# Flamingo block on one core: scores led by three units and softmax maxima turned into the bank of the weights products

**Profile.** The page is one execution under the profiler, slowest core; times in us unless marked ns, Lnnn a source line. Parts: engine busy times, 40 slices in busy tenths (PEclk is TensorE's granted clock), DMA queues, the critical chain, the costliest instruction groups (busy, mean ns, idle before and its releaser), DMA issues.

```text
span 521.9 us, 7851 instructions
## 1 busy us (share of the span) xinstructions
PE 491.2 (94%) x2663; PEld 355.3 (68%) x2663; DVE 340.2 (65%) x542; ACT 252.6 (48%) x457; POOL 233.3 (45%) x245
## 2 busy tenths in 40 slices
PE   4999988999999999989999999999999999999994
PEld 4865564665656656555567888888888888888883
DVE  6777885978898789897615267643776347543224
ACT  1176766877887888877742223222232222322220
POOL 6647444937565665522304531445225251261222
PEclk9998998999999999997999999999999999999998
DMA  6866767898988868871303020131001200021002
GB/s 169 164 170 176 209 156 217 213 236 219 252 241 210 223 179 234 230 202 61 100 27 122 0 82 0 40 121 47 33 0 60 100 0 0 0 90 73 1 0 84
DMA packets 39698, 61.85 MB, mean 119 GB/s; under 512 B 4640, under 2 KB 24688, under 8 KB 39152
## 3 DMA queue, kind: packets, MB, share of 16 engines
q1 hardware_dynamic: 38240, 59.58, 41.7%
q10 hardware_dynamic: 1424, 1.84, 1.6%
HBM read 35.40 MB, written 17.04 MB: 100 GB/s over the span
## 4 chain that ended last, share of the span: by engine, by line
PE 68%; DVE 19%; DMA 7%; issue 2%; SPq 2%; ACT 1%; POOL 0%; DVEq 0%; ACTq 0%; POOLq 0%
PE gu_ps L1270 29%; PE acc_ps L1292 16%; DVE negmax L717 13%; PE o_ps L1112 7%; PE t_ps L1098 6%; DMA q_st<-m_rows 6%; PE s_ps L1081 5%; PE gu_ps L1283 2%; DVE stats L701 2%; PE tr_ps L1087 1%; DVE attn L730 1%; SPq L354 1%; PE tr_ps L1120 1%; DMA q_st<-qt_parts 1%; DVE low_table L740 1%
## 5 line engine op out<-in xcount | busy, mean ns | idle before, releaser
L934 ACT ACTIVATE probs<-t_ps 128x512 f32<-128x512 f32 x256 | 147.8, 597 | 38.1 <-PE t_ps L1098 25.8
L717 DVE TENSOR_REDUCE negmax<-s_ps 128x4 f32<-128x1024 f32 x128 | 150.3, 1216 | 6.6 <-PE s_ps L1081 3.3
L1270 PE MATMUL gu_ps<-xt_hi,w_sb 128*128 128x512 f32 x328 | 129.7, 395 | 0.4 <-DVE hid L862 0.4
L1270 PE MATMUL gu_ps<-xt_lo,w_sb 128*128 128x512 f32 x328 | 129.5, 395 | 0.0
L656 POOL TENSOR_TENSOR hid_lo<-hid,hid_hi 128x512 fp32r<-128x512 f32 x44 | 57.1, 1297 | 138.2 <-ACT hid_hi L1032 120.0
L1098 PE MATMUL t_ps<-q_st,keys 68*128 68x512 f32 x256 | 109.3, 445 | 8.7 <-DMA q_st<-m_rows 6.8
L857 DVE SCALAR_TENSOR_TENSOR silu<-th,gu_ps 128x512 f32<-128x512 f32 x44 | 30.2, 687 | 99.5 <-ACT th L1024 99.5
L1081 PE MATMUL s_ps<-keys,q_st 65*128 65x256 f32 x512 | 83.3, 285 | 1.4 <-DMA q_st<-qt_parts 0.6
L1081 PEld LDWEIGHTS s_ps<-keys,q_st 65*128 65x128 f32 x512 | 78.3, 190 | 8.2 <-DVE negmax L717 2.5
L1024 ACT ACTIVATE th<-gu_ps,half_gs 128x512 f32<-128x512 f32 x44 | 30.2, 687 | 101.4 <-PE gu_ps L1270 88.8
L1270 PEld LDWEIGHTS gu_ps<-xt_hi,w_sb 128*128 128x128 f32 x328 | 61.6, 188 | 16.2 <-issue 0.8
(11 more groups left out here) (83 smaller groups left out, 452.2 us busy)
## 6 DMA issues: line engine op xcount, KB each, us to landing
q_st<-qt_parts SPq DMA_DIRECT2D x120, 128.0 KB, 4.4
w_scratch<-weights SPq DMA_DIRECT2D x16, 528.0 KB, 4.8
w_sb<-w_scratch SPq DMA_DIRECT2D x16, 528.0 KB, 5.5
x_scratch<-x_ring SPq DMA_DIRECT2D x8, 512.0 KB, 3.4
c_res<-x_scratch SPq DMA_DIRECT2D x4, 1024.0 KB, 5.2
out<-y_sb SPq DMA_DIRECT2D x16, 256.0 KB, 2.0
x_ring<-x SPq DMA_DIRECT2D x7, 512.0 KB, 5.6
k_raw<-ctx_t SPq DMA_DIRECT2D x28, 128.0 KB, 2.9
```

The source lines that it names most:

```text
L717: dve.tensor_reduce(negmax[u % 2][:, 4 * t:4 * t + 4], s_ps[t % 2][:, :, :], AX.X, ALU.max, negate=True).then_inc(max_done, 1)
L934: act.activation(probs[n % PSLOTS][:, :], t_ps[j % 2][:, :], ACT.Exp, scale=RSCALE).then_inc(exp_done, 1)
L1270: mm = pe.matmul(gu_ps[slot][:, half, :], as_kind(w[:, k, i * P:(i + 1) * P]), as_kind(part[:, k, :]), start=(k == 0 and part is xt_hi), s ...
```

**Starting point.**

| | before |
|---|---|
| time, median of 3 | 524.11 us |
| profiled execution: its own time | 523.68 us |
| profiled execution: span | 521.9 us |
| mean granted TensorE clock | 0.982 |
| TensorE matmul busy | 491.2 us (94%) |
| VectorE busy | 340.2 us (65%) |
| ScalarE busy | 252.6 us (48%) |
| chain that ended last | TensorE 68%, VectorE 19%, DMA 7% |

**Reference program.**

```python
# x (8, 256, 512), ctx (8, 256, 128); 32 query heads, 8 key/value heads, head width 16
x = x + tanh(g_xattn) * attention(layernorm(x), ctx, ctx)      # softmax(q k^T / 4) v, grouped heads
x = x + tanh(g_ffn) * ffn(layernorm(x))                        # 512 -> 1408 -> 512, ternary weights
# ffn: silu(x gate_w^T * gate_s) * (x up_w^T * up_s), then down_w^T * down_s
```

**Modification.** The number of units by which scores lead becomes three: steps 6, 9, 10 and 13 score one extra tile each, ahead of their weights products. From step 13 on the maxima of unit u + 2 are turned after the outputs of unit u - 1, into `o_ps` in place of `tr_ps`; VectorE splits them after its divisions; SyncE issues the rows' transfer last in its step. The next weights products wait until those rows are split. In steps 1 to 3 the transfer of the rows is issued ahead of the queries'.

```diff
 HEAD = 2
+GROWING = (6, 9, 10, 13)
+GROWN = GROWING[-1]
 
 def scored_in(u):
-    first = PAIRS * (u + HEAD)
-    return [divmod(n, PAIRS) for n in range(first, min(first + PAIRS, PAIRS * UNITS * B))]
+    first = PAIRS * (u + HEAD) + sum(v < u for v in GROWING)
+    last = PAIRS * (u + HEAD + 1) + sum(v <= u for v in GROWING)
+    return [divmod(n, PAIRS) for n in range(first, min(last, PAIRS * UNITS * B))]
 
 # SyncE
+                if 0 < u < UNITS:
+                    place_maxima(u + 1)
                 if u + 4 < ALL:
                     pass_q(u + 4)
-                if 0 < u < ALL - 1:
+                if UNITS <= u <= GROWN:
                     place_maxima(u + 1)
...
+            def place_ahead(u):               # called after step (and next_x) of every unit from batch 1 on
+                if GROWN <= u < ALL - 2:
+                    place_maxima(u + 2)
 
 # VectorE
-                turned_maxima = tr_ps[0:UH * ST, 0:P]
+                turned_maxima = (tr_ps if u <= GROWN + 1 else o_ps)[0:UH * ST, 0:P]
...
+                extra, scored = scored[:-PAIRS], scored[-PAIRS:]
...
-                if u + 1 < ALL:
+                for v, t in extra:
+                    maxima(v, t)
+                if u <= GROWN:
                     maxima_rows(u + 1)
                 for v, t in scored[0:2]:
                     maxima(v, t)
...
                     divide(u - 1, (k - 1) % UNITS, 1)
+                if GROWN <= u < ALL - 2:
+                    maxima_rows(u + 2)
 
 # TensorE
-            def turn_maxima(u):
+            def turn_maxima(u, into):
                 pe.wait_ge(max_done, PAIRS * (u + 1))
-                pe.transpose(tr_ps[0:UH * ST, 0:P], negmax[u % 2][:, :], ident[:, :]).then_inc(m_turned, 1)
+                pe.transpose(into[0:UH * ST, 0:P], negmax[u % 2][:, :], ident[:, :]).then_inc(m_turned, 1)
 ...
                     if reused:
                         pe.wait_ge(o_copied, u)
+                    if GROWN <= u < ALL - 2:
+                        pe.wait_ge(m_copied, u + 3)
...
                 shifted(b, k, 1, started)
+                for v, t in extra:
+                    scores(v, t)
                 if started:
                     for tt in range(TT):
                         weigh(*before, tt, u > 1)
-                    if early < ALL:
-                        ...            # waits for the last reader of tr_ps: now turned_free()
-                        turn_maxima(early)
+                    if u <= GROWN:
+                        turned_free()
+                        turn_maxima(early, tr_ps)
...
                 if started:
-                    if early < ALL:
+                    if u <= GROWN:
                         pe.wait_ge(m_copied, early + 1)
                     else:
-                        pe.wait_ge(o_normed, u - 1)
+                        turned_free()
                     turn_output(u - 1)
+                    if GROWN <= u < ALL - 2:
+                        turn_maxima(u + 2, o_ps)
```

More of the change, by code:

```diff
@@ L458, in _ @@
                     next_x(b, k)
+                    place_ahead(UNITS * b + k)
             for k in range(UNITS):
                 step(NORMS - 1, k, False, False)
+                place_ahead(UNITS * (NORMS - 1) + k)
             for b in (NORMS, LAST):
@@ L1157, in _ @@
                     pe.wait_ge(qt_lo_done, 1)
-                    turn_maxima(0)
+                    turn_maxima(0, tr_ps)
                 keep_busy(BUSY)
@@ L1173, in step, with turned_free @@
                 scored = scored_in(u)
+                extra, scored = scored[:-PAIRS], scored[-PAIRS:]
                 early = u + 1
+                def turned_free():
+                    if u == 1:
+                        pe.wait_ge(qt_copied, 2)
+                    elif k == 3 and norming:
+                        pe.wait_ge(qt_copied, 2 * (b + 1) + 1)
+                    elif k == 0 and not last:
+                        pe.wait_ge(qt_copied, 2 * b + 2)
+                    else:
+                        pe.wait_ge(o_normed, u - 1)
                 before = (b, k - 1) if k else (b - 1, UNITS - 1)
```

**Effect.** New time over old: 1.0107, so slower.

The changed kernel took 527.63 us, median of 4 runs (526.56 to 532.39), against 524.12 us for the kernel before (4 runs, 520.1 to 528.58). The ratio is 1.0107, with a 95% interval of 1.0054 to 1.016: slower by about 1%.

The account below looks back on a forecast made before the run. TensorE and VectorE were taken to bound the attention part in turn. Gains of 2 + 1 + 3.5 + 1 less 2.5 made 5 us off 524.1 us; forecast 519.2 us, range 513.5 to 525.0 us.

Parts of the forecast that it names:

- rows a unit ahead after unit 13: Attention steps after unit 13: VectorE's 0.66 us a step before the row copy and the wait for the rows' DMA should go.
- Four extra tiles cost 2.5 us: Four steps on the way: one extra score and one maximum of 1.2 us each; some hides in slack, 2.5 us doesn't.
- 2 us from steps set by VectorE: Attention steps: about 11 of the VectorE kind give 0.2 us each, 2 us, as the wait for turned maxima goes.
- 1 us from short waits: Before two other attention steps: short waits for the rows' DMA go, giving 1 us.
- 3.5 us at the half-clock products near the end: Step at 234.84 us: no 1.73 us wait for rows, weights products in 1.92 not 3.64 us; 3.5 us if clock keeps up.
- 1 us from a step without scores: End of the attention part: the step without scores comes one sooner and gives about 1 us.
- The rival of the prediction: Attention part: queries' landing takes 0.6 us in each of 16 steps, nothing won at 234.84; 530 us; slower by over 1%: 0.12.

**Why the prediction was wrong.**

Forecast were 519.2 us (513.5 to 525.0) and a gain of 5 us; measured were 527.63 us and a loss of 1% (ratio 1.0107). In what follows "products n" are the weights products of step n.

**The cause.** Two lines on SyncE made the kernel slower than before: in steps 1 to 3 they issue the transfer of the maxima's rows ahead of the queries'. The gain that should have stood against them had been used up by the four extra tiles of scores, through their place ahead of the weights products. With the old order of SyncE put back, and nothing else changed, the kernel took 1.003 of the time before (0.9999 to 1.0061) and not 1.0107 (1.0054 to 1.016): about 4 us, between intervals that just touch. With the extra tiles also moved behind the weights products it took 0.9913 (0.9871 to 0.9955): about 6 us more. What is left is a gain of some 4.5 us, near the 5 us of the forecast. So the order turned a tie into a loss, and the place of the tiles had turned a gain into a tie; by these ratios the second is no smaller than the first. The tiles behind the products under the new order were not run.

**The failed step: the sum had no term for SyncE's order.** The prediction went from "rows a unit ahead after unit 13" straight to the gains, and put the new order of steps 1 to 3 at nothing without giving a reason. Those two lines alone, in the kernel before, made it slower by 1.65% (1.0126 to 1.0204, 529.24 against 521.21 us). In the changed kernel's trace products 6 started at 79.4 us and not at 70.8 us; some of these 8.6 us came back by products 8, which followed 15.0 us later and not 17.9 us, because a wait for rows and its half-clock stretch at 79 us were gone. The rows of unit 5 were split by 61.53 us and issued at 64.04 us, since the queue still held the queries that had waited behind the rows before; TensorE stood 3.21 us for them and then ran its products in 3.64 us. The new order in steps 2 and 3 alone showed that wait (2.79 us) and cost 0.57% (0.16% to 0.98%). In step 1 alone it showed TensorE at 1.2 GHz from 44 to 54 us in the profile, but no cost on the mean of its ten runs (524.1 against 523.7 us), which fell into two groups 7 us apart; its price is not settled. Together the two parts cost more than the two apart, and how they join stays open.

**"Four extra tiles cost 2.5 us": mis-sized, and for the wrong reason.** The prediction priced VectorE's extra maximum, 1.2 us each. Three of the four tiles fall between products 8 and 14. That part took 44.2 us before, 49.0 us in the changed kernel, 50.8 us with SyncE's old order put back, and 45.3 us with the tiles and their maxima also moved behind the weights products, with the same number of maxima. So most of what they cost is the place: ahead of the products TensorE waited 1.16 and 0.79 us for a score buffer and then ran the products at about half its clock (3.16 and 3.64 us against 1.92 us). Behind them it waited for score buffers as long in sum (2.8 against 2.9 us over the attention part) but in shorter pieces, and the clock stayed at 1.00 from 98 to 140 us. Whether it is TensorE's tile or VectorE's maximum that has to move is not shown, as both were moved at once.

**"2 us from steps set by VectorE, 1 us from short waits": right in mechanism, and near in size.** Products 14 to 27 took 91.2 us in place of 93.6 us, 2.5 us by the unrounded times, at 7.0 us a step; VectorE's wait ahead of the split went to 0.0 us. The lead without the turning two units ahead did not do it (94.3 us).

**"3.5 us at the half-clock products near the end, 1 us from a step without scores": too much.** The forecast took the low clock there for the price of the wait ahead of it. The wait for the rows went (1.73 us before), but the products of the step before it now ran in 3.61 us, with no wait of more than 0.16 us in that step ahead of them. What took the clock down there is not shown. The part from products 27 to the last gave 2.6 us of 4.5 us.

**The rival of the prediction** (the queries' transfers have a step less to land and cost 0.6 us in each of 16 steps, and nothing is won at the half-clock products; 530 us) named nearly the measured time by a mechanism that did not occur: TensorE waited 0.4 us for queries in all of the attention part, 0.6 us before. By the prediction's own terms (524.1 - 5 + 3.5 + 9.6) it should have said 532 us. The loss did come from SyncE's transfers, but from their order in its queue, not from their landing. That the two times lie near each other is luck.

The Trainium skill, DMA: Bandwidth & Descriptors, in "Anatomy of one DMA — SWDGE (gpsimd) path", says, of transfers that GpSimd issues, that "DMA engines do not wait on semaphores", and that the wait is the issuing sequencer's, before it dispatches. The traces agree for SyncE: in the changed kernel its queue issued nothing from 48.33 to 54.51 us, while it waited for the rows of unit 4 (split by 54.48 us), and the queries behind, whose data GpSimd had made by 32.6 us, went out at 55.50 us in place of 46.81 us.

The Trainium skill, TensorE: Matmul & The Clock Gate, "Part 1: The HAM clock gate", says of the clock that "the default state is throttled, and activity releases the throttle". The traces agree in kind: the granted clock fell to 0.50 about the end of waits of 2.79 us and 3.21 us, and some 1.5 us after one of 1.80 us that ended at 42 us (changed kernel). They don't give the price of a wait by its length: 1.44 us at 64 us, in the kernel with the tiles behind, was followed by full clock; 1.44 us at 69 us, with the new order in step 1 alone, by half clock from about 71 to 78 us; and waits of 0.58 and 0.41 us close together at 132 us, in the changed kernel, by half clock for some 7 us.

**What to carry to other kernels.**

One engine's queue of transfers is worth reading as a program of its own: ahead of moving a transfer that waits for a late result, list what stands behind it, with the time that each issue takes (here 0.6 to 0.8 us), and see which of it is wanted next. Extra work that can stand either ahead of or behind a long product is worth trying in both places: here the same four tiles, with their maxima, took 1.2% less of the time behind it. When two edits of a change act in different parts of the time, run each alone: a sum that prices one of them says nothing of the other. In a kernel whose TensorE is 94% busy, read each wait with the clock behind it: in the changed kernel's attention part TensorE waited 12.1 us (14.1 us before), and the granted clock of 2 us windows from 20 to 260 us adds up to 13.6 us of lost clock (6.8 us before).

**What the runs showed of the hardware.**

A transfer of 128 KB took SyncE about 0.64 us to issue (2.48 to 2.60 us for four in the queues shown), so thirteen issues held the queue for 8.5 us; in that kernel (the new order in steps 2 and 3 alone) the DMA engines' share from 50 to 62 us was 0.83. At half clock a step's 16 weights products took 3.64 us against 1.92 us. The same wait of TensorE, 1.44 us, was followed by full clock in one trace and by half clock in another, and at 234 us in the changed kernel the clock fell with no wait above 0.16 us in the step. The spread between runs of one kernel comes near to what a change is worth: ten runs of the new order in step 1 alone fell into groups near 520.6 and 527.5 us. The mean granted clock was 0.969 to 0.982 in the longer runs and 0.980 to 0.989 in the shorter ones, but only one of them, a long one, was profiled, so it is not shown which stretch of half clock comes and goes.
